# Reordering the opening of a fused attention and mixture-of-experts kernel: an earlier weight load, split scaling of the first tiles, up products ahead of transposes

## The chip, the cores and the metric

The kernel runs on the eight cores of one Trainium2 chip, each with its own copy of the program and its own share of the data; the cores do not exchange anything. The time is the device time of the slowest core in microseconds. Each core has TensorE (PE, matrix products), VectorE (DVE), ScalarE (ACT), GpSimd (POOL) and SyncE (SP), which here only starts DMAs. Each engine works through its own list in order, and semaphores tie the lists together.

## The reference

For x of shape (8, 1024, 256), eight sequences of 1024 tokens:

```python
xn = _layernorm(x, axis=-1)
x = x + attn(xn, q, k, log_decay, norm_weight, o_w) + ffn(xn, w_gate, w1, w2, w3, sw1, sw2, sw3, expert_bias)

# attn: a linear recurrence per head, lam = sigmoid(log_decay)
S = lam * S + kh[:, None] * v_t[None, :]        # v = xn
o_t = einsum('hd,bhdv->bhv', qh, S)             # so o = (q.k per head) * e,  e_t = lam * e_{t-1} + xn_t
o = o * rsqrt(mean(o * o) + 1e-6) * norm_weight
return o @ o_w.T

# ffn: router over all 8192 tokens, top 2 of 8 experts inside the 2 best of 4 groups
scores = softmax(xf @ w_gate.T);  weights, topk_idx = ...
h = silu(grouped(routed_in, w1)) * grouped(routed_in, w3);  routed_out = grouped(h, w2)
shared = (silu(xf @ sw1.T) * (xf @ sw3.T)) @ sw2.T
out = shared.at[flat_idx].add(routed_out)       # flat_idx holds expert numbers 0..7, so only rows 0..7 get routed sums
```

## The kernel before, in words

Core c owns sequence c. It computes attention and the shared expert for its own 1024 tokens, and the router for all 8192 tokens, since the routed sum of its one extra row depends on how all tokens are grouped. The order on each engine is written out by hand; nothing is rescheduled.

**Own x.** The own sequence comes in four parts of 256 tokens (two tiles of 128 tokens each): `own_in[0]` to `own_in[3]`. SP issues these four loads, then the up weights `wup` (512 KB), then seven pieces of `xt` (1 MB each, all tokens transposed), then the down and output weights. For each part DVE runs `layer_norm(i)` (statistics, mean, variance), POOL runs `token_scale(i)` (`rstd` by a power, then `shift`), and the two tiles are scaled into `xn`: parts 0 and 1 by ACT, parts 2 and 3 by DVE (`normalize`). PE turns each part with `transposes(i)` (four 128x128 transposes). When both parts of a half are turned, ACT copies the half from PSUM with `copy_x` into `xnt` (two copies). `xnt` feeds three things: the shared expert's up products on PE (`up_part(i, m, n)`, 128x512 products, two passes each in fp32, `xnt_ready`), the router products of the own tokens (`route_own`), and the recurrence `scan(i)` on DVE, one scan of 512 tokens for each of two channel halves.

**The router.** For each piece of `xt`, PE makes `route_x(j)` (products with the gate weights) and `route_squares(j)` (sums of squares); the latter needs `squares(j)` from ACT, a square of 128x2048 elements. After both scans DVE squares e (`e_squares`), and PE sums that in `route_mean_squares`, between `route_x(3)` and `route_squares(3)`.

**The row.** One row of eight tokens (`row`) is normalized apart: DVE takes its statistics, POOL its `row_rstd` and `row_shift`, ACT scales it into `row_n`, and PE transposes that ahead of `route_x(2)`.

**Small values.** `qk` (q times k) goes through a product with `heads` on PE (`p_qk`, the sum over each head) into `c_col`. The column mean of the gate weights (`p_wg`) is copied to `top` and taken off the gate weights in `wgx`. `keep_clock(n)` makes n products of ones that nobody reads.

ACT's order around the change, which the change leaves as it is apart from the tiles it scales:

```python
            copy_x(0)
            copy_x(1)
            squares(1)
            act.wait_ge(row_step, 6)
            A.activation(row_n[:, :], row[:, :], ACT.Identity, bias=row_shift[:, :], scale=row_rstd[:, :])\
                .then_inc(row_norm, 1)
            silu(0, 0)
            squares(2)
            squares(3)
```

After this opening PE works through the rest of the router, the output and down products, and at the end the routed rows.

Of the kernel before, what the change touches and what calls it, by code (L numbers as in the profile page):

```python
# [42 lines left out]
S_Q, S_K, S_NW, S_LD, S_EB, S_WG = 0, 2, 4, 6, 8, 16  # L43
S_END = S_WG + KC * EO
OWN_TILES = NT * TT


def build(nc, x_t, x_own, x_row, small, w_up, w_down, w_o, w1, w2, w3, identity, consts, out_own, out_row):
# [13 lines left out]
    with ctx:  # L62
# [190 lines left out]
        @block.sync  # L253
        def _(sp):

            for i in range(OWN_PARTS):
                sp.dma_start(own[:, OT * i:OT * i + OT, :], x_ov[i]).then_inc(own_in[i], 16)
            sp.dma_start(wup[:, :, :], w_up.rearrange("p (k n) -> p k n", k=KC)).then_inc(up_in, 16)
            for i, (at, n) in enumerate(PIECES):
                sp.dma_start(xt[:, :, at:at + n], piece(at)).then_inc(xt_in[i], 16)  # L260
            sp.dma_start(wdn[:, :, :], w_down.rearrange("p (k n) -> p k n", k=KC)).then_inc(down_in, 16)
            sp.dma_start(wo[:, :, :], w_o.rearrange("p (k n) -> p k n", k=KC)).then_inc(o_in, 16)

            sp.wait_ge(xt_in[-1], 16)
            sp.wait_ge(x_routed, 3)
            sp.wait_ge(sq_ready, 3)
            for k in range(KC):
                sp.dma_start(w1_sb[:, k, :, :], w1[k].rearrange("p (g h) -> p g h", g=E)).then_inc(w1_in, 16)
            for k in range(KC):
                sp.dma_start(w3_sb[:, k, :, :], w3[k].rearrange("p (g h) -> p g h", g=E)).then_inc(w3_in, 16)  # L270
            sp.wait_ge(sq_routed, 5)
            sp.dma_start(w2_sb, w2.rearrange("h (g d) -> h g d", g=E)).then_inc(w2_in, 16)
            for i in range(OWN_PARTS):
                sp.wait_ge(y_ready, max(i, 1))
                sp.dma_start(out_v[i], own[:, OT * i:OT * i + OT, :]).then_inc(stored, 16)
            sp.wait_ge(row_done, 1)
            sp.dma_start(out_row, row_y[0:P:SLOT, :]).then_inc(stored, 16)
            sp.wait_ge(stored, 16 * (OWN_PARTS + 1))

        @block.gpsimd  # L280
        def _(pool):
# [21 lines left out]

            for i in range(OWN_PARTS):
                token_scale(i)
            G.memset(ws[:, :, 3 * E:SLOT], 0.0).then_inc(zeros_set, 1)
            pool.wait_ge(row_step, 4)
            G.tensor_tensor(row_rstd[:, :], row_var[:, :], power[0:E, :], ALU.pow).then_inc(row_step, 1)
            pool.wait_ge(row_step, 5)
            G.tensor_tensor(row_shift[:, :], row_neg[:, :], row_rstd[:, :], ALU.mult).then_inc(row_step, 1)  # L310
            pool.wait_ge(ms_read, 1)
            G.tensor_tensor(rms[:, :], rms[:, :], power[:, :].to_broadcast([P, OWN_TILES]), ALU.pow).then_inc(rms_ready, 1)
            pool.wait_ge(row_silu, 2)
# [16 lines left out]
        def _(act):  # L330
# [38 lines left out]
            A.activation(lam[:, :], par[:, S_LD:S_LD + KC], ACT.Exp, scale=-1.0).then_inc(decay_exp, 1)  # L369
            for i in range(OWN_PARTS // 2):  # L370
                act.wait_ge(ln_ready, i + 1)
                for t in range(OT * i, OT * i + OT):
                    A.activation(xn[:, t, :], own[:, t, :], ACT.Identity, bias=shift[:, t:t + 1],  # L373
                                 scale=rstd[:, t:t + 1]).then_inc(xn_ready[i], 1)
            copy_x(0)
            copy_x(1)
            squares(1)
# [76 lines left out]
        def _(dve):  # L454
# [9 lines left out]
            def layer_norm(i):  # L464
                at = slice(OT * i, OT * i + OT)
                dve.wait_ge(own_in[i], 16)
                for t in range(OT * i, OT * i + OT):
                    V.bn_stats(stats[:, t, :], own[:, t, :]).then_inc(stat_step, 1)
                dve.wait_ge(stat_step, 2 * OT * i + OT)
                for t in range(OT * i, OT * i + OT):  # L470
                    V.bn_aggr(mean_var[:, t, :], stats[:, t, :]).then_inc(stat_step, 1)
                dve.wait_ge(stat_step, 2 * OT * i + 2 * OT)
                V.tensor_scalar(var_eps[:, at], mean_var[:, at, 1], LN_EPS, None, ALU.add).then_inc(ln_stats, 1)
                V.tensor_scalar(neg_mean[:, at], mean_var[:, at, 0], -1.0, None, ALU.mult).then_inc(ln_stats, 1)
# [223 lines left out]
            V.memset(ones[:, :], 1.0).then_inc(ones_set, 1)  # L698
            V.memset(avg[:, :], 1.0 / DIM).then_inc(ones_set, 1)
            V.memset(ones_b[:, :], 1.0).then_inc(ones_set, 1)  # L700
            dve.wait_ge(small_in, 16)
            done(V.tensor_tensor(qk[:, :], par[:, S_Q:S_Q + KC], par[:, S_K:S_K + KC], ALU.mult))
            layer_norm(0)
            dve.wait_ge(decay_exp, 1)
            done(V.tensor_scalar(lam[:, :], lam[:, :], 1.0, None, ALU.add))
            done(V.reciprocal(lam[:, :], lam[:, :]))
            layer_norm(1)
            layer_norm(2)
            layer_norm(3)

            def normalize(i):
                dve.wait_ge(ln_ready, i + 1)
                for t in range(OT * i, OT * i + OT):
                    V.tensor_scalar(xn[:, t, :], own[:, t, :], rstd[:, t:t + 1], shift[:, t:t + 1], ALU.mult, ALU.add)\
                        .then_inc(xn_ready[i], 1)

            normalize(2)
            dve.wait_ge(zeros_set, 4)
            dve.wait_ge(gate_mean, 1)
            done(V.tensor_copy(top[:, 0:EO], p_wg))  # L720
            for k in range(KC):
                done(V.tensor_tensor(wgx_blocks[:, k, :, 0:EO], wg[:, k, :].unsqueeze(1).to_broadcast([P, SLOTS, EO]),
                                     top[:, 0:EO].unsqueeze(1).to_broadcast([P, SLOTS, EO]), ALU.subtract))
            normalize(3)
            dve.wait_ge(row_in, 16)
            V.bn_stats(row_stats[:, :], row[:, :]).then_inc(row_step, 1)
            dve.wait_ge(row_step, 1)
# [1 line left out]
            dve.wait_ge(row_step, 2)  # L729
            V.tensor_scalar(row_var[:, :], row_mv[:, 1:2], LN_EPS, None, ALU.add).then_inc(row_step, 1)  # L730
            V.tensor_scalar(row_neg[:, :], row_mv[:, 0:1], -1.0, None, ALU.mult).then_inc(row_step, 1)
            dve.wait_ge(qk_sum, 1)
            done(V.tensor_copy(c_col[:, :], p_qk))
            done(V.tensor_copy(own_one_b[:, :], own_one))
            V.tensor_tensor(c_sq[:, :], c_col[:, :], c_col[:, :], ALU.mult).then_inc(params, 1)
            V.tensor_tensor(o_scale[:, :], c_col[:, :], par[:, S_NW:S_NW + KC], ALU.mult).then_inc(params, 1)
            scan(0)
            scan(1)
            dve.wait_ge(params, 2)
            e_squares()  # L740
# [86 lines left out]
        def _(pe):  # L827
# [98 lines left out]
            for k in range(KC):  # L926
                last = T.matmul(p_wg, avg[:, :], wg[:, k, :], start=(k == 0), stop=(k == KC - 1))
            last.then_inc(gate_mean, 1)
            keep_clock(6)
            pe.wait_ge(ident_in, 16)  # L930
            transposes(0)
            transposes(1)
            keep_clock(3)
            pe.wait_ge(up_in, 16)
            pe.wait_ge(xnt_ready, 1)
            up_part(0, 0, 0, [0])
            transposes(2)
            pe.wait_ge(xnt_ready, 2)
            up_part(0, 0, 0, [1])
            transposes(3)  # L940
            pe.wait_ge(setup, 6)
            up_part(0, 0, 1)
            pe.wait_ge(cst_in, 16)
            T.matmul(p_qk, heads, qk[:, :], start=True, stop=True).then_inc(qk_sum, 1)
            pe.wait_ge(xnt_ready, 4)
            route_own(range(4), True)
            route_x(1)
            route_squares(1)
            pe.wait_ge(setup, 7)
            up_part(0, 1, 0)  # L950
            pe.wait_ge(row_norm, 1)
            for k in range(KC):
                last = T.transpose(p_row[:, k * E:k * E + E], row_n[:, k * P:(k + 1) * P], ident[0:E, 0:E])
# [232 lines left out]
```

## Time and profile before

| | |
|---|---|
| time, median of 3 runs | 85.11 us (84.68 to 86.1) |
| profiled execution, its own time | 84.5 us |
| span of its slowest core (core 7) | 82.7 us; the other cores 81.5 to 82.6 us |
| PE busy | 73.9 us, 89% of the span |
| DVE, ACT, POOL busy | 58.0, 46.4, 9.8 us |
| chain that ended last, by engine | PE 59%, DVE 22%, DMA 6% |
| DMA | 13.96 MB, mean 169 GB/s |

The span is counted from the first to the last instruction on the slowest core; 1.8 us of the execution lie outside it. Times inside the trace count from the start of that span. Matmul ends are modelled, so the spacing of starts tells more than the length of one.

### The profile page before, as it was taken

To read this page: it belongs to the slowest core of one execution; us is meant where nothing else is said; L and a number is where in the kernel's file an instruction comes from. 1 tells how busy PE (TensorE), PEld (TensorE's weight loads), DVE (VectorE), ACT (ScalarE), POOL (GpSimd) and SP (SyncE) were. 2 spreads that over 40 slices of the span, in tenths; PEclk is the share of its full clock that TensorE was granted. 3 is DMA by queue.
4 is the path that set the end of the run, shared out by engine and by line. 5 is a ranking of instruction groups with operands and counts; after the bars stand their busy time and mean duration, and the time that the engine had idled before them with its cause. 6 is when DMAs were issued, how large, how long until landed. Compare 5 with 4: busy or idle time off the path is not lost.

```text
span 82.7 us, 1890 instructions; the slowest of 8 cores (81.5 to 82.7 us)
## 1 busy us (share of the span) xinstructions
PE 73.9 (89%) x742; PEld 47.7 (58%) x742; DVE 58.0 (70%) x197; ACT 46.4 (56%) x65; POOL 9.8 (12%) x30
## 2 busy tenths in 40 slices
PE   3999499999979999999999999996995949999880
PEld 3998376553634544535538882784883716656560
DVE  2078993299993689999998999995029286599710
ACT  0335552999923999960856924267200993858000
POOL 6005763000000006100002000024000000000000
PEclk9999999999999999999999999999999999999999
DMA  0899999999999998799998000000000000003730
GB/s 17 213 213 271 340 301 277 333 353 366 359 315 317 349 307 320 183 256 234 285 291 309 8 0 0 0 0 0 8 0 4 0 0 0 0 0 109 279 135 1
DMA packets 4681, 13.96 MB, mean 169 GB/s; under 512 B 568, under 2 KB 832, under 8 KB 4544
## 3 DMA queue, kind: packets, MB, share of 16 engines
q1 hardware_dynamic: 4216, 13.63, 53.2%
q10 hardware_dynamic: 456, 0.21, 1.0%
q8 instruction: 6, 0.10, 0.5%
q14 instruction: 3, 0.02, 0.1%
HBM read 12.79 MB, written 1.05 MB: 167 GB/s over the span
## 4 chain that ended last, share of the span: by engine, by line
PE 59%; DVE 22%; DMA 6%; issue 3%; ACT 3%; POOL 2%; POOLq 0%; SPq 0%; DVEq 0%
PE pair L842 16%; PE pair L899 15%; PE pair L854 10%; DMA own<-x_own 6%; DVE e_sb L483 6%; DVE xt L516 3%; PE pair L1064 3%; PE pair L1050 3%; DVE own L496 2%; PE pair L1006 2%; DVE own L493 2%; PE pair L1024 2%; PE pair L833 2%; PE pair L921 1%; PE pair L1075 1%
## 5 line engine op out<-in xcount | busy, mean ns | idle before, releaser
L842 PE MATMUL pair<-xnt,wup 128*128 128x512 f32 x32 | 16.0, 611 | 0.0
L921 PE MATMUL pair<-ones 128*128 128x128 f32 x54 | 9.0, 327 | 1.3 <-DVE ones_b L700 1.3
L451 ACT ACTIVATE xt<-pair 128x1024 f32<-128x1024 f32 x8 | 8.1, 1025 | 2.6 <-PE pair L1064 2.6
L921 PEld LDWEIGHTS pair<-ones 128*128 128x128 f32 x54 | 8.2, 236 | 1.5 <-DVE ones_b L700 1.3
L842 PEld LDWEIGHTS pair<-xnt,wup 128*128 128x128 f32 x32 | 5.3, 189 | 5.0 <-issue 4.9
L899 PE MATMUL pair<-wdn,xn 128*128 128x256 f32 x32 | 8.1, 391 | 0.0
L899 PE MATMUL pair<-wo,e_sb 128*128 128x256 f32 x32 | 7.7, 382 | 0.0
L350 ACT ACTIVATE sq_b<-xt 128x2048 f32<-128x2048 f32 x4 | 7.4, 1902 | 0.0
L854 PE MATMUL pair<-xt,wgx 128*32 128x256 f32 x112 | 7.4, 382 | 0.0
L899 PEld LDWEIGHTS pair<-wdn,xn 128*128 128x128 f32 x32 | 5.7, 190 | 1.6 <-issue 0.8
L899 PEld LDWEIGHTS pair<-wo,e_sb 128*128 128x128 f32 x32 | 5.9, 190 | 0.9 <-issue 0.2
L1064 PE MATMUL pair<-a_blk,ws_tr_sb 128*128 128x512 f32 x16 | 5.6, 440 | 0.8 <-DVE ws_tr_sb L795 0.8
L350 ACT ACTIVATE sq<-xt 128x2048 f32<-128x2048 f32 x3 | 5.6, 1906 | 0.0
L854 PEld LDWEIGHTS pair<-xt,wgx 128*32 128x32 f32 x112 | 3.3, 109 | 3.4 <-issue 1.5
L1075 PE MATMUL pair<-xt,ws 128*32 128x128 f32 x128 | 4.9, 278 | 0.1
L795 DVE CAST ws_tr_sb<-pair 128x512 fp32r<-128x512 f32 x3 | 2.1, 691 | 3.5 <-PE pair L1050 3.5
L361 ACT ACTIVATE l_sb<-pair 128x512 f32<-128x512 f32 x2 | 1.2, 598 | 5.9 <-PE pair L854 5.9
L1075 PEld LDWEIGHTS pair<-xt,ws 128*32 128x32 f32 x128 | 3.1, 109 | 2.2 <-ACT xt L451 1.1
L854 PE MATMUL pair<-sq_b,wsq 128*32 128x256 f32 x64 | 4.2, 380 | 0.0
L413 ACT ACTIVATE xt<-pair 128x512 f32<-128x512 f32 x3 | 1.8, 598 | 3.7 <-PE pair L899 3.7
L373 ACT ACTIVATE xn<-own,shift,rstd 128x256 f32<-128x256 f32 x4 | 2.2, 595 | 3.0 <-POOL shift L302 3.0
L1050 PE MATMUL pair<-ident,ws 128*128 128x128 f32 x16 | 2.5, 279 | 1.4 <-DVE ws L790 1.4
(178 smaller groups left out, 128.5 us busy)
## 6 DMA issues: line engine op xcount, KB each, us to landing
xt<-x_t SPq DMA_DIRECT2D x7, 1024.0 KB, 17.4
xt<-w SPq DMA_DIRECT2D x4, 512.0 KB, 7.0
own<-x_own SPq DMA_DIRECT2D x4, 256.0 KB, 5.5
sq<-w SPq DMA_DIRECT2D x1, 1024.0 KB, 11.4
out_own<-own SPq DMA_DIRECT2D x4, 256.0 KB
wup<-w_up SPq DMA_DIRECT2D x1, 512.0 KB, 7.7
wdn<-w_down SPq DMA_DIRECT2D x1, 256.0 KB, 20.8
wo<-w_o SPq DMA_DIRECT2D x1, 256.0 KB, 17.7
```

The source lines that it names most:

```text
L350: A.activation(sq_of[a][:, :, h * HALF:h * HALF + HALF], xt[:, :, HALF * j:HALF * j + HALF], ACT.Square).then_inc(sq_ready, 1)
L373: A.activation(xn[:, t, :], own[:, t, :], ACT.Identity, bias=shift[:, t:t + 1], scale=rstd[:, t:t + 1]).then_inc(xn_ready[i], 1)
L451: A.activation(s_rows[:, n % ROW_BUFS, :], z[n % 2][:, :], ACT.Silu).then_inc(row_act_ready, 1)
L483: V.tensor_tensor_scan(e_sb[:, k, TILE * i:TILE * i + TILE], lam[:, k:k + 1].to_broadcast([P, TILE]), xnt[:, i, k, :], start, ALU.mult, AL ...
L516: V.scalar_tensor_tensor(e_sq[:, k, :], e_sb[:, k, :], c_sq[:, k:k + 1], e_sb[:, k, :], ALU.mult, ALU.mult).then_inc(esq_ready, 1)
L842: last = T.matmul(up[i][2 * m + n], wup[:, k, cols], xnt[:, i, k, :], start=(k == 0), stop=(k == KC - 1))
L854: last = T.matmul(to[:, halves, :], w[:, SLOT * slot:SLOT * slot + SLOT], groups[:, c, halves, :], start=(start and j == 0), stop=(stop an ...
L899: last = T.matmul(bank_of[:, t * DIM:(t + 1) * DIM], rows_of(t, k), w[:, k, :], start=(k == 0), stop=(k == KC - 1))
L921: T.matmul(bank[6][:, 0:P], ones[:, :], ones[:, :], start=True, stop=True)
L1050: last = T.transpose(p_wst[:, j * P:(j + 1) * P], ws[:, t:t + 4, :].rearrange("p t r -> p (t r)"), ident)
L1064: last = T.matmul(z[n % 2][:, j * TILE:(j + 1) * TILE], ws_t[q][:, at * P:(at + 1) * P], a_blk[:, :, :].rearrange("p t h -> p (t h)"), sta ...
L1075: last = T.matmul(p_acc[SLOT * c:SLOT * c + SLOT, :], ws[:, 8 * n + j, :], s_rows[:, n % ROW_BUFS, j * HID:(j + 1) * HID], start=(n == 0 a ...
```

## The change

SP issues the up weights after the second part of own x instead of after the fourth. Of parts 0 and 1 ACT scales the first tile only, and DVE the second, from mean and `rstd` without `shift`; `normalize` now waits for `rstd` alone. DVE's list is written anew: `layer_norm(2)` and `layer_norm(3)` come after the small values and between the `normalize` calls, `c_col` is copied before `normalize(3)`, and `scan(0)` follows directly, ahead of the row's statistics. POOL clears `ws` after the row's two operations instead of before. On PE, filler products drop from 6 to 2 ahead of `transposes(0)`, and one is put between `transposes(0)` and `transposes(1)`; both halves of the first up product, the head sum `p_qk` and the second up product come ahead of `transposes(2)`; `route_own` is cut in two; and `up_part(0, 1, 0)` moves ahead of the router products.

```diff
+QK_SETUP, TOP_SETUP, WGX_SETUP, C_SETUP = 1, 4, 6, 7
...
             for i in range(OWN_PARTS):
+                if i == 2:
+                    sp.dma_start(wup[:, :, :], w_up.rearrange("p (k n) -> p k n", k=KC)).then_inc(up_in, 16)
                 sp.dma_start(own[:, OT * i:OT * i + OT, :], x_ov[i]).then_inc(own_in[i], 16)
-            sp.dma_start(wup[:, :, :], w_up.rearrange("p (k n) -> p k n", k=KC)).then_inc(up_in, 16)
...
-                for t in range(OT * i, OT * i + OT):
-                    A.activation(xn[:, t, :], own[:, t, :], ACT.Identity, bias=shift[:, t:t + 1],
-                                 scale=rstd[:, t:t + 1]).then_inc(xn_ready[i], 1)
+                t = OT * i
+                A.activation(xn[:, t, :], own[:, t, :], ACT.Identity, bias=shift[:, t:t + 1],
+                             scale=rstd[:, t:t + 1]).then_inc(xn_ready[i], 1)
...
+            layer_norm(0)
+            layer_norm(1)
+            normalize(0, [1])
             dve.wait_ge(small_in, 16)
             done(V.tensor_tensor(qk[:, :], par[:, S_Q:S_Q + KC], par[:, S_K:S_K + KC], ALU.mult))
-            layer_norm(0)
+            normalize(1, [1])
             dve.wait_ge(decay_exp, 1)
...
-            layer_norm(1)
-            layer_norm(2)
-            layer_norm(3)
...
             done(V.tensor_copy(top[:, 0:EO], p_wg))
+            layer_norm(2)
             for k in range(KC):
...
+            normalize(2)
+            layer_norm(3)
+            dve.wait_ge(qk_sum, 1)
+            done(V.tensor_copy(c_col[:, :], p_qk))
             normalize(3)
+            scan(0)
             dve.wait_ge(row_in, 16)
...
-            keep_clock(6)
+            keep_clock(2)
             pe.wait_ge(ident_in, 16)
             transposes(0)
+            keep_clock(1)
             transposes(1)
             keep_clock(3)
             pe.wait_ge(up_in, 16)
             pe.wait_ge(xnt_ready, 1)
             up_part(0, 0, 0, [0])
-            transposes(2)
             pe.wait_ge(xnt_ready, 2)
             up_part(0, 0, 0, [1])
+            pe.wait_ge(cst_in, 16)
+            pe.wait_ge(setup, QK_SETUP)
+            T.matmul(p_qk, heads, qk[:, :], start=True, stop=True).then_inc(qk_sum, 1)
+            pe.wait_ge(setup, TOP_SETUP)
+            up_part(0, 0, 1)
+            transposes(2)
+            pe.wait_ge(setup, WGX_SETUP)
+            route_own(range(2), True)
             transposes(3)
-            pe.wait_ge(setup, 6)
-            up_part(0, 0, 1)
-            pe.wait_ge(cst_in, 16)
-            T.matmul(p_qk, heads, qk[:, :], start=True, stop=True).then_inc(qk_sum, 1)
+            pe.wait_ge(setup, C_SETUP)
+            up_part(0, 1, 0)
             pe.wait_ge(xnt_ready, 4)
-            route_own(range(4), True)
+            route_own(range(2, 4), True)
             route_x(1)
             route_squares(1)
-            pe.wait_ge(setup, 7)
-            up_part(0, 1, 0)
             pe.wait_ge(row_norm, 1)
```

PE's list of before, from the first half of the first up product to the squares of the first piece. Transposes are the rows from `ident,xn`, up products those from `xnt,wup`, `route_own` the row from `xnt,wgx`:

```order
L842 MATMUL pair2<-xnt,wup 128x512
L833 MATMUL pair1<-ident,xn 128x128 x4
L842 MATMUL pair2<-xnt,wup 128x512
L833 MATMUL pair1<-ident,xn 128x128 x4
L842 MATMUL pair2<-xnt,wup 128x512 x2
L944 MATMUL pair3<-qk,cst 128x2
L863 MATMUL pair3<-xnt,wgx 32x256 x8
L854 MATMUL pair3<-xt,wgx 32x256 x8
L854 MATMUL pair3<-sq,wsq 32x256 x8
L842 MATMUL pair3<-xnt,wup 128x512 x2
```

The same stretch of PE's list now:

```order
L847 MATMUL pair2<-xnt,wup 128x512 x2
L947 MATMUL pair3<-qk,cst 128x2
L847 MATMUL pair2<-xnt,wup 128x512 x2
L838 MATMUL pair1<-ident,xn 128x128 x4
L868 MATMUL pair3<-xnt,wgx 32x256 x4
L838 MATMUL pair1<-ident,xn 128x128 x4
L847 MATMUL pair3<-xnt,wup 128x512 x2
L868 MATMUL pair3<-xnt,wgx 32x256 x4
L859 MATMUL pair3<-xt,wgx 32x256 x8
L859 MATMUL pair3<-sq,wsq 32x256 x8
```

The transposes of parts 2 and 3 moved behind the head sum and the second up product, those of part 3 also behind half of `route_own`, and the third up product moved ahead of the router products.

DVE's list of before, from the scaling of the last part to the second scan (`row_stats` to `row_neg` are the row's statistics, the rows into `e_sb` the scans):

```order
L714 TENSOR_SCALAR xn<-own,rstd,shift 128x256 x2
L726 BN_STATS row_stats<-row 8x6
L728 BN_AGGR row_mv<-row_stats 8x2
L730 TENSOR_SCALAR row_var<-row_mv 8x1
L731 TENSOR_SCALAR row_neg<-row_mv 8x1
L733 COPY c_col<-pair 128x2
L734 CAST own_one_b<-cst 128x8
L735 TENSOR_TENSOR c_sq<-c_col 128x2
L736 TENSOR_TENSOR o_scale<-c_col,par 128x2
L483 SCALAR_TENSOR_TENSOR e_sb<-lam,xnt 128x512 x2
L483 SCALAR_TENSOR_TENSOR e_sb<-lam,e_sb,xnt 128x512 x2
```

The same stretch of DVE's list now:

```order
L729 COPY c_col<-pair 128x2
L707 TENSOR_SCALAR xn<-own,mean_var,rstd 128x256 x2
L485 SCALAR_TENSOR_TENSOR e_sb<-lam,xnt 128x512 x2
L733 BN_STATS row_stats<-row 8x6
L735 BN_AGGR row_mv<-row_stats 8x2
L737 TENSOR_SCALAR row_var<-row_mv 8x1
L738 TENSOR_SCALAR row_neg<-row_mv 8x1
L740 CAST own_one_b<-cst 128x8
L741 TENSOR_TENSOR c_sq<-c_col 128x2
L742 TENSOR_TENSOR o_scale<-c_col,par 128x2
L485 SCALAR_TENSOR_TENSOR e_sb<-lam,e_sb,xnt 128x512 x2
```

The first scan and the copy of `c_col` moved ahead of the row's statistics, which now stand between the two scans.

## Rows read from the trace of the kernel before

**Rows 1.** The page: busy us and share; granted clock in 40 slices.
```profile
PE 73.9 (89%) x742; PEld 47.7 (58%) x742; DVE 58.0 (70%) x197; ACT 46.4 (56%) x65; POOL 9.8 (12%) x30
...
PEclk9999999999999999999999999999999999999999
```

**Rows 2.** The chain that ended last: start us, us, what.
```profile
1.18 5.28 DMA own<-x_own
...
8.95 1.10 ACT xn L373 x2
...
18.94 2.48 DVE e_sb L483 x2
...
21.50 2.49 DVE xt L516 x2
```

**Rows 3.** Timeline of PE, 10 to 27 us: start, us, what, idle before.
```profile
10.09 0.66 PE L833 MATMUL pair<-ident,xn 128*128 128x128 f32 x4 [1.07 <-ACT xn L373]
...
13.54 0.60 PE L833 MATMUL pair<-ident,xn 128*128 128x128 f32 x4
13.98 1.88 PE L842 MATMUL pair<-xnt,wup 128*128 128x512 f32 x4
...
15.91 1.07 PE L863 MATMUL pair<-xnt,wgx 128*32 128x256 f32 x16
16.79 1.05 PE L854 MATMUL pair<-xt,wgx 128*32 128x256 f32 x16
...
21.65 1.05 PE L854 MATMUL pair<-sq_b,wsq 128*32 128x256 f32 x16
22.51 1.05 PE L854 MATMUL pair<-xt,wgx 128*32 128x256 f32 x16
24.04 1.07 PE L871 MATMUL pair<-xt,wsq 128*32 128x256 f32 x16 [0.48 <-DVE xt L516]
...
25.91 1.13 PE L842 MATMUL pair<-xnt,wup 128*128 128x512 f32 x2
```

**Rows 4.** Timeline of ACT, 13 to 27 us.
```profile
13.96 1.09 ACT L342 ACTIVATE xnt<-pair 128x512 f32<-128x512 f32 x2 [2.30 <-PE pair L833]
14.93 1.91 ACT L350 ACTIVATE sq<-xt 128x2048 f32<-128x2048 f32 x1
16.73 0.59 ACT L379 ACTIVATE row_n<-row,row_shift,row_rstd 8x256 f32<-8x256 f32 x1
...
19.13 3.70 ACT L350 ACTIVATE sq_b<-xt 128x2048 f32<-128x2048 f32 x2
...
26.11 0.60 ACT L361 ACTIVATE l_sb<-pair 128x512 f32<-128x512 f32 x1 [2.79 <-PE pair L854]
```

**Rows 5.** SP's issue of the up weights, and its time to landing.
```profile
2.57 0.43 SPq L258 DMA_DIRECT2D wup<-w_up  x1
...
wup<-w_up SPq DMA_DIRECT2D x1, 512.0 KB, 7.7
```

**Rows 6.** Timeline of DVE and POOL, 6 to 17 us.
```profile
6.55 0.76 DVE L468 BATCH_NORM_STATS2 stats<-own 128x6 f32<-128x256 f32 x2 [0.23 <-DMA own<-x_own]
...
7.77 0.75 DVE L468 BATCH_NORM_STATS2 stats<-own 128x6 f32<-128x256 f32 x2
7.94 0.69 POOL L299 TENSOR_TENSOR rstd<-var_eps,power 128x2 f32<-128x2 f32 x1 [0.83 <-DVE neg_mean L474]
...
10.19 0.73 DVE L714 TENSOR_SCALAR xn<-own,rstd,shift 128x256 f32<-128x256 f32 x2
...
11.04 0.42 DVE L722 TENSOR_TENSOR wgx<-par,top 128x18 f32<-128x18 f32 x2
...
12.27 0.41 DVE L726 BATCH_NORM_STATS2 row_stats<-row 8x6 f32<-8x256 f32 x1
...
13.82 0.18 POOL L310 TENSOR_TENSOR row_shift<-row_neg,row_rstd 8x1 f32<-8x1 f32 x1
...
16.56 2.34 DVE L483 TENSOR_TENSOR_SCAN e_sb<-lam,xnt 128x512 f32<-128x512 f32 x2
```

More of the change, by code:

```diff
@@ L305, in _ @@
                 token_scale(i)
-            G.memset(ws[:, :, 3 * E:SLOT], 0.0).then_inc(zeros_set, 1)
             pool.wait_ge(row_step, 4)
@@ L310, in _ @@
             G.tensor_tensor(row_shift[:, :], row_neg[:, :], row_rstd[:, :], ALU.mult).then_inc(row_step, 1)
+            G.memset(ws[:, :, 3 * E:SLOT], 0.0).then_inc(zeros_set, 1)
             pool.wait_ge(ms_read, 1)
@@ L700, in _, with normalize @@
             V.memset(ones_b[:, :], 1.0).then_inc(ones_set, 1)
+            def normalize(i, tiles=range(OT)):
+                dve.wait_ge(rstd_step, i + 1)
+                for t in tiles:
+                    n = OT * i + t
+                    V.tensor_scalar(xn[:, n, :], own[:, n, :], mean_var[:, n, 0:1], rstd[:, n:n + 1],
+                                    ALU.subtract, ALU.mult).then_inc(xn_ready[i], 1)
+            layer_norm(0)
+            layer_norm(1)
+            normalize(0, [1])
             dve.wait_ge(small_in, 16)
             done(V.tensor_tensor(qk[:, :], par[:, S_Q:S_Q + KC], par[:, S_K:S_K + KC], ALU.mult))
-            layer_norm(0)
+            normalize(1, [1])
             dve.wait_ge(decay_exp, 1)
@@ L706, in _ @@
             done(V.reciprocal(lam[:, :], lam[:, :]))
-            layer_norm(1)
-            layer_norm(2)
-            layer_norm(3)
[L711 to L717, printed above, removed]
             dve.wait_ge(zeros_set, 4)
@@ L731, in _ @@
             V.tensor_scalar(row_neg[:, :], row_mv[:, 0:1], -1.0, None, ALU.mult).then_inc(row_step, 1)
-            dve.wait_ge(qk_sum, 1)
-            done(V.tensor_copy(c_col[:, :], p_qk))
+            dve.wait_ge(cst_in, 16)
             done(V.tensor_copy(own_one_b[:, :], own_one))
@@ L736, in _ @@
             V.tensor_tensor(o_scale[:, :], c_col[:, :], par[:, S_NW:S_NW + KC], ALU.mult).then_inc(params, 1)
-            scan(0)
             scan(1)
```

## The prediction

> **What bounds the kernel now.** I read the page first: PE is busy for 89% of the span, at a granted clock that the rows show at full speed (2.4 GHz) throughout [rows 1]. So what counts is when PE's real work begins and where it stops. The chain of waits gives the beginning: the second part of own x lands at 1.18 + 5.28 = 6.46 us, and after its statistics, POOL's power and ACT's two tiles PE starts transposing it at 10.09, after a hole of 1.07 us [rows 2, 3]. From there PE's timeline has one more hole before 26 us: the sums of squares of e start at 24.04, 0.48 us late, behind DVE's squares of e [rows 2, 3]. Third, ACT: it idles until PE has transposed part 3, then copies, squares, scales the row, and squares two pieces without a gap (13.96 to 19.13 + 3.70 = 22.83), and rests 2.79 us only after that [rows 4]. Its first `sq_b` half ends at 19.13 + 1.85 = 20.98, and PE takes it at 21.65 [rows 3, 4]: slack of 0.67 us at most. That is the number to keep in mind, since the change makes part 3's transposes later.
>
> **Part 1: the first tiles.** Today ACT scales both tiles of part 1 from 8.95 in 1.10 us [rows 2]. One tile is half, so ACT is done at about 9.52. DVE's tile waits for POOL's `rstd`, which ends at 7.94 + 0.69 = 8.63, and takes half of the 0.73 of a pair: done by about 9.05 [rows 6]. The transposes of part 1 start at about 9.59 instead of 10.09: **-0.50 us**. For part 0 nothing is won, because DVE scales its tile only after part 1's statistics, from 7.77 to about 8.15 [rows 6], and PE waits for both tiles. The fewer filler products cost nothing while the hole they leave does not slow the clock (a rival, below).
>
> **Part 2: the weight load.** `wup` landed at 2.57 + 7.7 = 10.27 [rows 5], a little ahead of its first product, which also needs ACT's copy of the transposes; an earlier landing alone gives **0**. It pushes parts 2 and 3 back. Three transfers, 1 MB in all, landed between 6.46 and 10.27, so 0.75 MB puts part 2 at about 9.3 and part 3 at 10.3. DVE comes to part 2 at about 9.65 (second tile until 9.05, then three small operations of about 0.2 each, by the 0.42 for two [rows 6]), so the cover is 0.3 us. The bounds are 0 and, if a landing is as late as 10.0, +0.35 on all that follows on DVE.
>
> **Part 3: DVE's new order.** From the start of a part's statistics to the end of its `rstd` are 8.63 - 6.55 = 2.08 us [rows 6]. Part 2: 9.65 + 2.08 = 11.73 (the two `wgx` operations, 0.42, fit into that wait), two tiles until 12.5. Part 3: 12.5 + 2.08 = 14.6, two tiles until 15.38. PE had part 3 waiting for its turn before; now DVE delivers it at 15.38. The first scan then runs from 15.38 to 17.72 (2.34 us [rows 6]) instead of from 16.56. But the row's statistics now stand behind it. From their start to the end of POOL's `row_shift` are 14.00 - 12.27 = 1.73 us [rows 6], so `row_shift` comes at 17.72 + 1.73 = **19.45** instead of 14.00. POOL's clearing of `ws`, now behind that, has no reader near. The second scan follows the vector part of the row's work (about 0.9, an estimate: half of the 1.73) and three small operations (about 0.35): 18.97, against 18.94 now [rows 2]. So e's squares end near 24.0 as before, and the early first scan gains **0**.
>
> **Part 4: PE's new order.** Ahead of part 3's transposes (13.54 now) come the second up product with the head sum (13.98 to 15.91: 1.93) and half of `route_own` (half of 16.79 - 15.91: 0.44) [rows 3]. With the 0.50 from part 1 that makes 13.54 + 1.93 + 0.44 - 0.50 = **15.41**, which happens to meet DVE's 15.38. So part 3 is transposed 1.87 us later.
>
> **Part 5: who is late next.** ACT's list is in order and its two copies wait for part 3. They start at 13.96 + 1.87 = 15.83; the square of the first piece goes from 16.80 to 18.71 [rows 4]. PE reaches the products of that square at about 19.1, so nothing is lost there. Then ACT wants to scale the row at 16.73 + 1.87 = 18.60, but the row's shift is there at 19.45 only: ACT waits, and everything behind (a table load, a silu, the two `sq_b` halves) is queued behind that wait. The row starts at 19.47, 2.74 later than the 16.73 of now, and the first `sq_b` half ends at 20.98 + 2.74 = 23.72. PE, 0.50 ahead, comes to it at 21.15 and stands until 23.77, **2.12 us** later than the 21.65 of now. Some of this is got back: between the following products and the sums of e's squares PE lost 24.04 - 22.51 - 0.86 = 0.67 us (0.86 being the spacing 22.51 - 21.65) [rows 3], and this wait is over when PE gets there, at about 25.5. The second half is ready at 23.72 + 1.85 = 25.6, before PE's 26.4.
>
> **The sum:** +2.12 - 0.67 = **+1.45 us** from 26 us on. Behind that, ACT's rest of 2.79 us shrinks to about 1.4, so it copies the logits right behind PE again, DVE too waits for PE there, and everything shifts together: the rest of the kernel keeps its length. The profiled execution of 84.5 us (82.7 of span and 1.8 around it) becomes 85.95. That execution lies 0.6 under the median of the runs; on the median the same sum is 85.11 + 1.45 = 86.56, and I say **86.5 us**. Bounds of the sum: without any wait for the row (0.87 less) it is about +0.6; with part 2 landing at 10.0 it is about +1.8.
>
> **A rule beside it.** What the rows show of the clock: it stays at full speed over the hole of 1.07 us [rows 1, 3]; a hole of 2.4 us, as I expect here between about 21.3 and 23.8, no row shows. The Trainium skill, page "TensorE: Matmul & The Clock Gate", Part 1, "What's actually happening", says that the throttled state is the default and "activity releases the throttle". By that rule PE's new hole, or the one left by the missing filler, could set TensorE back to 1.2 GHz; by the rows so far the sum stands as above. It is the first rival.
>
> **Rivals.** (a) *The clock falls in the new hole.* If PE's 2.4 us of waiting drop the clock to the lower of its two levels, the work behind it runs at half speed until the clock returns. The four groups of route products behind the hole are about 4 x 0.86 = 3.4 us; at half clock they cost at most 3.4 more, and half of that, 1.7, is my middle: +3.2 in all, 88.3 us. For it: no hole of that length stands in the trace before 26 us. Against: the 1.07 us hole did nothing to the clock, and PE works without a stop up to the new one. It decides from any drop of PEclk between 20 and 28 us.
> (b) *Not slower: ACT is not late.* If ACT got its two copies and the row soon enough that the first `sq_b` half ends by about 22, PE would next be held by e's squares at 24.0, as now; the change would then be worth 0, 85.1 us. It cannot be much better, since all of the 0.50 won at the start runs into that same wait, unless DVE's chain also is shorter by some tenths: 84.6. For it: the 15.4 is a sum of some ten short steps, and each tenth too many in it goes straight into ACT's start and into the row. Against: the copies ahead of that square in ACT's list need part 3, and both PE's own order and DVE's `normalize(3)` put it past 15 us; two separate chains would have to be shorter than I count.
> (c) *The change doesn't do what it says*: the first tiles come no earlier, since part 1's landing and POOL's power are untouched. Then the 0.50 is 0; but the later steps hang on ACT, whose start is DVE's 15.4 as well as PE's, so it costs under 0.5: 86.5 to 87.0, inside my range.
>
> **How the numbers follow.** The forecast, ACT late behind part 3 and the row, gets 0.62, with its own range from +0.6 to +2.2: 85.7 to 87.3. (a) gets 0.16, (b) 0.17, (c) 0.05. About 2% (1.7 us) is what a measurement of this kernel can tell from no change. The forecast's +1.45 lies just under that, so about two thirds of it and nearly all of (b) count as within 2%: 0.42 + 0.10 + 0.03 = 0.55. Slower: 0.20 from the forecast, all of (a) and the rest of (c): 0.38. Faster is a corner of (b): 0.07. The range reaches from (b)'s 84.7 to just short of (a)'s middle, 88.0.
>
> **What would show it.** Right: transposes of part 3 at about 15.4 us; ACT's row scaling behind an idle of about 0.75 us that POOL's `row_shift` ends; a hole on PE of 2 to 2.6 us ahead of the `sq_b` products that ACT ends, and no hole ahead of the sums of e's squares; the first up product after those squares at about 27.4 instead of 25.91 [rows 3]. Wrong: `sq_b` products that start before 22.5, a row scaling that doesn't wait, e's squares that end well before 24, or a PEclk under 9 around 24 us. What would make it wrong: landings other than in order of issue, or an ACT order that differs from the list.

## The result

The change made the kernel slower: 88.86 us (88.75 to 89.27, 4 runs) against 85.6 for the kernel before in the same runs, a ratio of 1.0492 [1.0465, 1.052]. The prediction was 86.5 with a range up to 88.0, so the measured time lies 0.9 us outside it. This ratio and all below leave out disturbed executions (of the kernel before, in the later runs, the longer ones, in which a core or two showed a mean clock of 0.98), so 1.0492 is more than 88.86 / 85.6.

The profiled execution took 89.27 us, its slowest core, core 3, 87.5. The first view of after is the page with its clock line, the second the spans of two of the cores and their mean granted clocks:

```profile
PE 76.5 (87%) x736; PEld 48.4 (55%) x736; DVE 58.4 (67%) x199; ACT 45.4 (52%) x63; POOL 10.4 (12%) x30
...
PEclk9999999999995799999999999999999999999999
```

```profile
core 3: 87.5 us, clock 0.980
...
core 7: 85.0 us, clock 0.999
```

Against [rows 1] PE is busy for 2.6 us more with six instructions less, and two slices have a 5 and a 7 where all were 9. Next, the windows of PE on core 3: length, PE's busy time and count, granted clock, DMA share and GB/s.

```profile
21.00:24.60 3.60, 2.00 (x28) 1.00 1.03 344
24.60:26.30 1.70, 0.83 (x16) 0.99 0.97 292
26.30:29.70 3.40, 3.40 (x40) 0.50 1.02 339
29.70:33.00 3.30, 3.30 (x28) 1.00 0.98 306
```

The clock is at full speed (2.4 GHz) up to 26.3 us, at half (1.2 GHz) for 3.4 us, and back. Seven of the eight cores have one such stretch: six behind a PE hole of 2.06 to 2.42 us that ends between 23 and 26 us; core 1 in the opening, at 11.0, behind a hole of 2.13 us that ended at 9.1. Core 7 had a hole of 2.42 us too and kept its clock; it is the core that shows the rest of the change without the fall. PE's timeline of core 3 after, with the row that answers to each of [rows 3]:

```profile
9.56 0.66 PE L838 MATMUL pair<-ident,xn 128*128 128x128 f32 x4 [0.52 <-ACT xn L375]
...
14.51 0.60 PE L838 MATMUL pair<-ident,xn 128*128 128x128 f32 x4
15.04 1.06 PE L868 MATMUL pair<-xnt,wgx 128*32 128x256 f32 x8
16.62 0.66 PE L838 MATMUL pair<-ident,xn 128*128 128x128 f32 x4 [0.53 <-DVE xn L707]
...
25.47 1.21 PE L859 MATMUL pair<-sq_b,wsq 128*32 128x256 f32 x16 [2.42 <-ACT sq_b L352]
26.43 1.95 PE L859 MATMUL pair<-xt,wgx 128*32 128x256 f32 x16
28.14 1.81 PE L876 MATMUL pair<-xt,wsq 128*32 128x256 f32 x16
...
30.75 1.13 PE L847 MATMUL pair<-xnt,wup 128*128 128x512 f32 x2
```

The first of these transposes is part 1, the second part 2, the third part 3. Part 3 comes at 16.62 instead of 13.54, the `sq_b` products start at 25.47 instead of 21.65, and behind them groups that took 1.05 take up to 1.95. ACT's timeline, the answer to [rows 4]:

```profile
17.09 1.08 ACT L344 ACTIVATE xnt<-pair 128x512 f32<-128x512 f32 x2 [5.98 <-PE pair L838]
18.06 1.91 ACT L352 ACTIVATE sq<-xt 128x2048 f32<-128x2048 f32 x1
21.11 0.60 ACT L381 ACTIVATE row_n<-row,row_shift,row_rstd 8x256 f32<-8x256 f32 x1 [1.14 <-POOL row_shift L311]
...
23.52 3.70 ACT L352 ACTIVATE sq_b<-xt 128x2048 f32<-128x2048 f32 x2
```

ACT now waits 1.14 us for the row's shift, and its first `sq_b` half is done 4.4 us later than before. And DVE's and POOL's, the answer to [rows 6]:

```profile
10.80 0.75 DVE L470 BATCH_NORM_STATS2 stats<-own 128x6 f32<-128x256 f32 x2 [1.20 <-DMA own<-x_own]
...
15.83 0.74 DVE L707 TENSOR_SCALAR xn<-own,mean_var,rstd 128x256 f32<-128x256 f32 x2 [0.82 <-POOL rstd L301]
...
16.48 2.33 DVE L485 TENSOR_TENSOR_SCAN e_sb<-lam,xnt 128x512 f32<-128x512 f32 x2
...
19.82 2.45 DVE L485 TENSOR_TENSOR_SCAN e_sb<-lam,e_sb,xnt 128x512 f32<-128x512 f32 x2
20.26 0.82 POOL L311 TENSOR_TENSOR row_shift<-row_neg,row_rstd 8x1 f32<-8x1 f32 x1
```

DVE waits 1.20 us for part 2 of own x, and `row_shift`, 0.18 us before, takes 0.82 beside the second scan, whose first half ends at the same time. From the first up product after the squares on, everything is 4.84 us later (30.75 for 25.91 [rows 3]), which is the whole difference of the two spans, 87.5 - 82.7 = 4.8.

### The profile page after: what moved, and what is told of

It reads as the page before. It is cut to its first block, busy times and chain, and to the rows that moved or that the text cites. A ratio compares the mean times of both kernels' runs of the same rounds, so it can differ in the third digit from the quotient of the medians.

```text
span 87.5 us, 1880 instructions; the slowest of 8 cores (85.0 to 87.5 us)
## 1 busy us (share of the span) xinstructions
PE 76.5 (87%) x736; PEld 48.4 (55%) x736; DVE 58.4 (67%) x199; ACT 45.4 (52%) x63; POOL 10.4 (12%) x30
## 3 DMA queue, kind: packets, MB, share of 16 engines
HBM read 12.79 MB, written 1.05 MB: 158 GB/s over the span
## 4 chain that ended last, share of the span: by engine, by line
PE 53%; DVE 18%; DMA 10%; ACT 6%; POOL 4%; issue 3%; SPq 1%; POOLq 0%; DVEq 0%
PE pair L904 14%; PE pair L859 13%; PE pair L847 11%; DMA own<-x_own 10%; PE pair L1073 3%; DVE e_sb L485 3%; PE pair L1059 3%; DVE own L498 2%; PE pair L1015 2%; ACT sq_b L352 2%; DVE own L495 2%; PE pair L1033 2%; PE pair L876 2%; DVE xn L707 2%; DVE stats L470 2%
## 5 line engine op out<-in xcount | busy, mean ns | idle before, releaser
L859 PE MATMUL pair<-xt,wgx 128*32 128x256 f32 x112 | 9.2, 419 | 0.0
L470 DVE BATCH_NORM_STATS2 stats<-own 128x6 f32<-128x256 f32 x8 | 3.0, 417 | 5.0 <-DMA own<-x_own 5.0
L859 PEld LDWEIGHTS pair<-xt,wgx 128*32 128x32 f32 x112 | 3.8, 117 | 3.6 <-issue 2.1
L344 ACT ACTIVATE xnt<-pair 128x512 f32<-128x512 f32 x4 | 2.2, 594 | 6.5 <-PE pair L838 6.5
L859 PEld LDWEIGHTS pair<-sq_b,wsq 128*32 128x32 f32 x64 | 2.0, 114 | 4.9 <-ACT sq_b L352 2.9
```

What stands on the lines that cost most here:

```text
L344: A.activation(xnt[:, i, k, :], tp[i][k], ACT.Copy).then_inc(xnt_ready, 1)
L859: last = T.matmul(to[:, halves, :], w[:, SLOT * slot:SLOT * slot + SLOT], groups[:, c, halves, :], start=(start and j == 0), stop=(stop an ...
```

## The experiments

My theory after the result: the row's statistics behind the first scan make ACT late, ACT makes the hole on PE, and the hole drops the clock. Rivals: the clock falls because the opening has fewer filler products; the lateness comes from part 2, which now lands behind the up weights; or it comes from PE's own new order. "Before" and "after" name the two kernels; all ratios are to the kernel before.

**The hole filled.** In after, products that nobody reads go into the hole, 14 in the first kernel and 7 in the second:

```diff
-            def keep_clock(n):
+            def keep_clock(n, to=6):
...
-                    T.matmul(bank[6][:, 0:P], ones[:, :], ones[:, :], start=True, stop=True)
+                    T.matmul(bank[to][:, 0:P], ones[:, :], ones[:, :], start=True, stop=True)
...
             route_x(2)
+            keep_clock(14, 0)
```

> The changed kernel with 14 unread products of ones on PE between the second route_x and the sq_b products, that is inside the hole of 2.4 us. Theory M (the hole lets the clock fall): the stretch of 3.4 us at half clock behind the hole is gone on most cores, the sq_b products still start at about 25 us, and the time falls by about 1.7 us, from 1.049 of the kernel before to about 1.03. Rival F (the clock falls because the opening has fewer filler products): the half-clock stretch stays, and the time with it, 1.049.

With 14: 1.0403 [1.0351, 1.0456]. No core shows half clock any more, but the filler outlasts the wait: on core 3 it ran from 22.54 for 3.39 us, and the `sq_b` products started at 25.86, some 1.3 us later than ACT's half allowed. So the second kernel took half as much (`keep_clock(7, 0)`).

> The changed kernel with 7 unread products of ones in the hole ahead of the sq_b products instead of 14, so that they end before ACT's half is ready. Theory M: the sq_b products start when ACT's half is ready, as in the changed kernel (14 products held them up by 0.9 to 1.3 us), and the clock holds in most executions: about 1.029. If the clock falls nevertheless, 1.049.

With 7: 1.0291 [1.0268, 1.0313], clock 0.999 to 1.000 on every core. PE's timeline of core 3 there:

```profile
22.44 1.83 PE L926 MATMUL pair<-ones 128*128 128x128 f32 x14
24.93 1.07 PE L859 MATMUL pair<-sq_b,wsq 128*32 128x256 f32 x16 [0.66 <-ACT sq_b L352]
```

A wait of 0.66 us is left, the groups behind it take 1.07 again, and the opening, with its fewer filler products, was as in after. So the fall costs 1.0492 - 1.0291 = 0.020, or 1.7 us, and the hole sets it off; the opening's filler is out as the cause on the six cores that fell behind this hole. Whether it is the cause of core 1's fall in the opening, behind the hole of 2.13 us, was not tried. The Trainium skill, page "TensorE: Matmul & The Clock Gate", Part 1, "What's actually happening", says that "activity releases the throttle"; this pair of runs agrees: 0.50 of the clock behind a hole of 2.42 us, 1.00 with products in it.

**The row first.** In after, the block of row statistics goes back ahead of the last tiles and the first scan:

```diff
             done(V.tensor_copy(c_col[:, :], p_qk))
-            normalize(3)
-            scan(0)
             dve.wait_ge(row_in, 16)
             V.bn_stats(row_stats[:, :], row[:, :]).then_inc(row_step, 1)
...
             V.tensor_scalar(row_neg[:, :], row_mv[:, 0:1], -1.0, None, ALU.mult).then_inc(row_step, 1)
+            normalize(3)
+            scan(0)
```

> The changed kernel with the row's statistics on DVE ahead of the scaling of part 3, so ahead of the first scan. Theory M: ACT no longer waits for the row (1.14 us of idle before gone), sq_b products start about 1.1 us earlier, at about 24.3, and the hole shrinks to about 1.3 us; the clock may then hold, so 1.1 to 2.8 us less: 1.036 to 1.016. POOL's row_shift now falls beside the first scan: if a scan holds POOL, it ends with the first scan's first half and lasts well over 0.18 us, without harm. Rival W (the late landings behind the weight load are all of the loss): no change, 1.049.

1.0148 [1.0107, 1.0189]. ACT no longer waits for the row, the hole is 1.28 us on every core, and the clock holds on all eight. This one move gives back 0.034, 2.9 us; against the filled hole, where the clock holds too, it is 1.0291 - 1.0148 = 0.014, 1.2 us. DVE's, POOL's and ACT's timelines of core 2 there:

```profile
15.60 2.32 DVE L485 TENSOR_TENSOR_SCAN e_sb<-lam,xnt 128x512 f32<-128x512 f32 x2
15.84 2.09 POOL L311 TENSOR_TENSOR row_shift<-row_neg,row_rstd 8x1 f32<-8x1 f32 x1
...
19.57 0.58 ACT L381 ACTIVATE row_n<-row,row_shift,row_rstd 8x256 f32<-8x256 f32 x1
```

POOL's 8x1 operation ends with the scan, 2.09 us after its start, and it costs nothing here, since ACT wants it at 19.57 only.

**The weights last again.** In after, `wup` is issued behind all four own parts:

```diff
-                if i == 2:
-                    sp.dma_start(wup[:, :, :], w_up.rearrange("p (k n) -> p k n", k=KC)).then_inc(up_in, 16)
                 sp.dma_start(own[:, OT * i:OT * i + OT, :], x_ov[i]).then_inc(own_in[i], 16)
+            sp.dma_start(wup[:, :, :], w_up.rearrange("p (k n) -> p k n", k=KC)).then_inc(up_in, 16)
```

> The changed kernel with the up weights loaded behind all four parts of own x, as before. Theory M: part 2 lands at about 7.4, DVE's chain is no longer late, part 3 is transposed at about 15.4 instead of 16.6, so 1.2 us less; the hole stays 2.4 us long and the clock still falls: about 1.035. Rival W (the landings are all of the loss): 1.00.

1.0416 [1.034, 1.0493]. Part 2 lands at 6.5 to 7.7 us, as before the change, yet part 3 is transposed at 15.5 to 16.6 us where I expected 15.4, hardly earlier than on the seven cores of after that kept their clock until then (15.3 to 16.6): PE itself is not ready for it. The holes are 1.28 to 1.98 us, and only the two cores with the longest (1.97 and 1.98) fell to half clock, so the slowest core gained little, and the interval overlaps that of after. Windows of PE on one of the two:

```profile
26.00:29.40 3.40, 3.40 (x40) 0.50 0.98 325
```

**Both together**, the row first and the weights last:

> The changed kernel with both of these: up weights behind own x, and the row's statistics ahead of the scaling of part 3. Theory M: part 3 transposed at 15.4, no wait for the row, first sq_b half at about 22.9, hole about 1.7 us, sums of e's squares without a wait; without a fall of the clock +0.6 us on the kernel before, 1.007, with it 1.027. What is left is then PE's order alone. Rival O (PE's new order is harmless): 0.99 to 1.00.

1.0149 [1.010, 1.0197], as with the row alone. Once the row is first, the weights' place is worth nothing on balance. Early parts don't help where PE's list gates part 3: on PE's timeline of core 7 there, 9.51 for part 1, 16.15 for part 3, 6.64 us, where the prediction had 5.82 (15.41 - 9.59). And the late weights now cost something, since the first up product comes earlier than in the kernel before: four of the eight cores wait for them, 0.38 to 1.03 us. PE's timeline of core 6:

```profile
10.52 1.98 PE L846 MATMUL pair<-xnt,wup 128*128 128x512 f32 x4 [1.03 <-DMA wup<-w_up]
```

**PE's order alone.** The kernel before with only PE's list of after, and filler as before:

```diff
             up_part(0, 0, 0, [0])
-            transposes(2)
             pe.wait_ge(xnt_ready, 2)
             up_part(0, 0, 0, [1])
-            transposes(3)
...
+            up_part(0, 0, 1)
+            transposes(2)
+            route_own(range(2), True)
+            transposes(3)
+            up_part(0, 1, 0)
...
-            route_own(range(4), True)
+            route_own(range(2, 4), True)
```

> The kernel before with PE's new order alone (filler products, DVE, ACT, POOL and SP as before). By what the runs so far show, part 3 is transposed 6.5 us after part 1 instead of 3.45, so at about 16.6 us; ACT's copies and squares shift by 3.0 us, the row is there in time, the sq_b products start at about 24.1 instead of 21.65 behind a hole of about 1.3 us, the clock holds, and 0.67 us of the wait for e's squares is got back: +1.7 us, 1.020. By the prediction's price for half of route_own (0.44 us) it would be +1.1 us, 1.013. Rival O (the order is harmless, the loss is DVE's and the loads'): 1.00.

1.0197 [1.0145, 1.0248], the clock whole. It gives the price of PE's list by itself, and it shows where it lies; PE's timeline of core 1:

```profile
10.57 0.66 PE L834 MATMUL pair<-ident,xn 128*128 128x128 f32 x4 [1.16 <-ACT xn L374]
...
16.05 1.06 PE L864 MATMUL pair<-xnt,wgx 128*32 128x256 f32 x8
17.04 0.66 PE L834 MATMUL pair<-ident,xn 128*128 128x128 f32 x4
```

Half of `route_own`, eight records, fills 16.05 to 17.04: 0.99 us, where all sixteen fill 0.88 in [rows 3] (15.91 to 16.79). Half of the column groups take as long as all of them.

**`route_own` whole.** The kernel with both moves again, and the two halves joined behind the third up product:

```diff
             transposes(2)
-            pe.wait_ge(setup, WGX_SETUP)
-            route_own(range(2), True)
             transposes(3)
...
-            route_own(range(2, 4), True)
+            route_own(range(4), True)
```

> The kernel with weights behind own x and the row ahead of the scaling of part 3, and besides with route_own in one piece behind the third up product, so that part 3's transposes follow part 2's at once. If half of route_own costs as much as the whole (about 1.06 us ahead of part 3), part 3 is transposed about 0.9 us earlier (then DVE's scaling of part 3 at about 15.2 is the next bound), sq_b products 0.9 us earlier, and the time falls from 1.015 to 1.004. If the half costs 0.44, the gain is under 0.4 us: 1.010 to 1.015.

1.0080 [1.0053, 1.0107], 0.007 or 0.6 us under the kernel with the cut where I expected 0.9, and the whole one takes what a half took. On four cores PE now waits 0.29 to 0.32 us for DVE's part 3. PE's timeline of core 0:

```profile
16.06 0.66 PE L837 MATMUL pair<-ident,xn 128*128 128x128 f32 x4 [0.32 <-DVE xn L706]
...
18.36 1.07 PE L867 MATMUL pair<-xnt,wgx 128*32 128x256 f32 x16
```

**The weights' move alone**, in the kernel before:

```diff
+                if i == 2:
+                    sp.dma_start(wup[:, :, :], w_up.rearrange("p (k n) -> p k n", k=KC)).then_inc(up_in, 16)
                 sp.dma_start(own[:, OT * i:OT * i + OT, :], x_ov[i]).then_inc(own_in[i], 16)
-            sp.dma_start(wup[:, :, :], w_up.rearrange("p (k n) -> p k n", k=KC)).then_inc(up_in, 16)
```

> The kernel before with the up weights loaded ahead of parts 2 and 3, and nothing else. Theory M: part 2 lands at 9.5 to 10.5 instead of 7.4, DVE scales it 2 us later, and PE waits about 0.9 us ahead of the transposes of part 2; all behind that shifts: 1.007 to 1.015. Rival H (the landing is hidden): 1.00.

1.019 [1.013, 1.0251], a bit more than I expected. Part 2 lands at 8.8 to 10.2 us, DVE waits up to 2.34 us for it, and PE up to a microsecond for its tiles (core 1):

```profile
13.41 0.66 PE L834 MATMUL pair<-ident,xn 128*128 128x128 f32 x4 [1.01 <-DVE xn L715]
```

So the move costs where nothing else delays part 3, and is hidden where PE's new order does. In this profile core 6 fell to half clock in the opening, behind a hole of 1.37 us, and is 0.6 us longer than the next core; the two other executions behind the ratio have one such core as well (mean clock 0.98), 0.5 and 0.8 us longer than the next. Less 0.6 us the ratio would be about 1.012, inside the expected range. Core 5 had a hole of 1.37 us too and kept its clock, so whether the move brings the fall is not shown.

**The scan held back.** In after, the second scan waits until `row_shift` is done, so that no scan runs beside it:

```diff
+            dve.wait_ge(row_step, 6)
             scan(1)
```

> The changed kernel with one more wait: the second scan on DVE starts only when POOL's two operations on the row are done. Theory M (a scan keeps POOL from starting or ending its operation): row_shift takes 0.18 us instead of 0.82, ACT scales the row 0.64 us earlier, the hole on PE shrinks from 2.4 to about 1.8 us, and e's squares come about 0.7 us later, without harm. With the clock falling as before 1.041, without a fall 1.02. Rival (row_shift is slow by itself there): it still takes 0.82, and the time is 1.049 or a little more.

1.0284 [1.0217, 1.0351]. Timelines of POOL and DVE, core 0:

```profile
19.42 0.18 POOL L311 TENSOR_TENSOR row_shift<-row_neg,row_rstd 8x1 f32<-8x1 f32 x1
19.63 2.46 DVE L485 TENSOR_TENSOR_SCAN e_sb<-lam,e_sb,xnt 128x512 f32<-128x512 f32 x2 [0.57 <-POOL row_shift L311]
```

`row_shift` is back at 0.18 us on every core. A wait of 0.57 us on DVE saves 1.0492 - 1.0284 = 0.021, 1.8 us: the row comes 0.64 earlier, the holes shrink to 1.33 to 1.91 us, and seven of the eight cores keep their clock. The eighth had a hole of 1.91, and so had one that kept it.

**The early scan alone.** The kernel before, with the first scan ahead of `c_col`'s copy but behind the row's statistics:

```diff
+            scan(0)
             dve.wait_ge(qk_sum, 1)
             done(V.tensor_copy(c_col[:, :], p_qk))
...
-            scan(0)
             scan(1)
```

> The kernel before with the first scan moved ahead of the copy of c_col, behind the row's statistics, and nothing else. Theory M: the first scan starts at about 13.2 instead of 16.6, the second at about 16.6 instead of 18.9, e's squares end about 2.3 us earlier, the wait of 0.48 us ahead of their sums on PE is gone: -0.66 us, 0.992. Rival: 1.00, if PE meets ACT's second sq_b half or another wait there instead.

0.9948 [0.9925, 0.9972]. The first scan starts at about 13 us, and the wait ahead of the sums of e's squares (0.48 in [rows 3]) is gone. POOL's `row_rstd` is stretched to 2.52 us by the scan, but ACT wants the row later than that. In the profiled execution one core fell to half clock in the opening, behind a hole of 1.65 us.

**Split and early scan.** The kernel before, with the first tiles of parts 0 and 1 scaled by both engines, the early scan, part 3 scaled ahead of `wgx`, and part 3's transposes right behind part 2's:

```diff
+            layer_norm(0)
+            layer_norm(1)
+            normalize(0, [1])
...
+            normalize(1, [1])
             layer_norm(2)
             layer_norm(3)
...
+            scan(0)
             dve.wait_ge(qk_sum, 1)
...
-            transposes(2)
             pe.wait_ge(xnt_ready, 2)
             up_part(0, 0, 0, [1])
+            transposes(2)
             transposes(3)
```

> The kernel before with only those ideas of the change that the account says should pay, put where they hold nothing up: the first two parts scaled by ACT and DVE together, part 3's transposes directly behind part 2's and ahead of the second up product, the row's statistics ahead of the first scan, and the first scan as soon as part 3 is scaled. Loads, filler products and route_own as before. Theory M: transposes of part 1 at about 9.6 (-0.5 us), sq_b products about 0.5 us earlier than before without a hole, e's squares 1.5 to 2 us earlier so that the sums of squares wait for nothing (-0.66 us): about -1.1 us, 0.987. Rival N (PE's opening is bound by something not yet seen): 1.00.

0.9974 [0.9953, 0.9995], less than expected. My reading is that the two tiles that DVE takes over push its later work back, while PE asks for part 3 earlier; the two were not tried apart. PE's and ACT's timelines of core 2:

```profile
13.66 0.66 PE L835 MATMUL pair<-ident,xn 128*128 128x128 f32 x4 [0.49 <-DVE xn L705]
```

```profile
17.68 0.60 ACT L379 ACTIVATE row_n<-row,row_shift,row_rstd 8x256 f32<-8x256 f32 x1 [0.67 <-POOL row_shift L310]
```

**One tile and the early scan.** So only part 1's second tile goes to DVE, behind part 2's statistics:

```diff
-                for t in range(OT * i, OT * i + OT):
+                for t in range(OT * i, OT * i + OT - i):
...
             layer_norm(2)
+            normalize(1, [1])
             layer_norm(3)
...
+            scan(0)
             dve.wait_ge(qk_sum, 1)
...
-            scan(0)
             scan(1)
```

> The kernel before with the first scan moved up as in the run before, and with the second tile of part 1 alone scaled by DVE, behind the statistics of part 2 (part 0 stays with ACT, so DVE gets one tile more and not two). Theory M: ACT's tile of part 1 ends 0.5 us earlier, PE's transposes of part 1 start at about 9.6 where they started at 10.1, DVE has parts 2 and 3 scaled in time (by about 11.3 and 12.6, against PE's 11.7 and 13.0), the row is there when ACT wants it, and all behind that comes 0.5 us earlier on top of the scan's gain: 0.987 to 0.990. Rival N: DVE's extra tile makes part 2 or 3, or the row, late again, as in the run with both tiles: 0.995 to 0.998.

0.9887 [0.9864, 0.9911], 83.92 us: as expected, and faster than both kernels. On core 1, the slowest, PE's transposes of part 1 start 10.09 - 7.04 = 3.05 us after that part's statistics, where the kernel before took 10.09 - 6.55 = 3.54 [rows 3, 6]: the tile's 0.5 us. PE comes to e's squares without a wait, and POOL's shift of the row is ready at 16.79, ahead of ACT's 16.82. Timelines of DVE, PE and POOL:

```profile
7.04 0.75 DVE L468 BATCH_NORM_STATS2 stats<-own 128x6 f32<-128x256 f32 x2 [0.57 <-DMA own<-x_own]
```

```profile
10.09 0.65 PE L834 MATMUL pair<-ident,xn 128*128 128x128 f32 x4 [0.20 <-ACT xn L373]
...
23.41 1.05 PE L872 MATMUL pair<-xt,wsq 128*32 128x256 f32 x16
```

```profile
16.61 0.18 POOL L310 TENSOR_TENSOR row_shift<-row_neg,row_rstd 8x1 f32<-8x1 f32 x1
```

## Why the prediction was wrong, step by step

**Part 1, right.** The transposes of part 1 start at 9.56 on core 3, predicted 9.59; part 1 had landed there at 6.4, much as in [rows 2]. The fewer filler products were priced at nothing unless the clock fell; on core 1 it did fall behind a hole there, and their share in that is not shown.

**Part 2, mis-sized.** "Part 2 at about 9.3", bound 10.0: it landed at 10.7 on core 3 and 9.1 to 10.7 over the cores. I had scaled the landing by bytes alone; with the weights behind all parts the same kernel has it at 6.5 to 7.7, so the weights ahead of it cost some 3 us. On core 3 this delays all of DVE by 1.2 us (statistics at 10.80 for 9.65, part 3 scaled at 16.57 for 15.38). The 0 for an earlier landing of the weights fails too: with the first up product moved ahead, weights issued last keep PE waiting up to 1.03 us (the run with both moves).

**Part 3, right in its chain, one term off.** The row's statistics behind the scan make ACT wait, 1.14 us for 0.87. But `row_shift` was taken at its 0.18 us of before and lasted 0.82: +0.64. That it is the scan's doing is shown by the run that holds the scan back. The early scan gained 0 here, as said.

**Part 4, one term off, hidden on core 3.** "Half of `route_own` (0.44)" takes 1.0, so PE was ready for part 3 at 16.09, not 15.41. On core 3 DVE came 0.53 us later still, so part 3 was transposed at 16.62, 1.21 late, by the landing; with an early landing PE's own 0.6 is what counts, as the run with whole `route_own` shows.

**Part 5, right in kind.** The hole is 2.42 us, ended by ACT's `sq_b` (predicted 2 to 2.6), and e's squares no longer end a wait. That its length fits is partly luck: PE came to it at 25.47 - 2.42 = 23.05 where I had 21.15, and ACT's half, done at 23.52 + 1.85 = 25.37 for 23.72, was late by nearly as much. The `sq_b` products start at 25.47 for 23.77: +1.70, which is the 1.2 of the late part 3 and the 0.64 of `row_shift`, less some tenths.

**The step that failed: that the clock holds.** The sum let "everything" shift together, with the clock at full speed as over the hole of 1.07 us. Rival (a), given 0.16, came true instead. From the `sq_b` products to ACT's copy of the logits core 7, which kept its clock, needs 3.79 us, core 3 5.48: +1.69, which is the 1.7 that I had priced for the rival. I had it as the middle between 0 and 3.4, so the fit is luck; what the rows show is 3.4 us at half clock, half of which is lost. The run with seven products in the hole gives the same 1.7 another way.

**The sum.** +1.45 as predicted, +1.70 from the two mis-sized terms, +1.69 from the clock: 4.84. The spans of the two profiled executions differ by 87.5 - 82.7 = 4.8. This execution is the longest of its kernel; the ratio of 1.0492 is about 4.2 us, so the typical one has some tenths less of these terms. Either term alone on top of the forecast gives about 88.3, just past the range's 88.0. The clock I had priced only on top of the forecast as it stood; of the other I had priced +0.35 for a late landing and nothing for a longer `row_shift`, and all came together.

What stays open is why holes of like length (1.91 or 2.42 us) drop the clock on one core and not on another.

## What to carry to other kernels

Before an operation is moved behind a long one, follow every reader of its result to the engine that sets the end: here eight numbers behind a scan cost more than all the moved products. Price a new hole on PE by what it does to the clock too, and test it with a few unread products in it, sized to end before the wait does. Put tiny GpSimd operations where no long VectorE scan runs, and don't cut products that lie on different column groups by group.

## What the runs showed of the hardware

**A short GpSimd operation that starts beside a VectorE scan can last as long as the scan.** `row_shift` takes 0.18 us alone, 0.82 and 2.09 us beside one; `row_rstd` takes 0.55 alone and 2.52 beside one, of which 0.35 lie behind the scan's end. The Trainium skill, page "SBUF — State Buffer", "Terms", says that VectorE and GpSimd arbitrate for one pair of ports, held for the full instruction. In after this agrees: `row_shift` ends with the scan's first half. In the kernel with the row first it was held through both halves (15.84 + 2.09 against 15.60 + 2.32), so more than one instruction; why the two differ was not tried. Not every operation was held: in after `row_rstd`, begun 0.18 us ahead of the second scan, kept its 0.55, and the clearing of `ws`, which only writes, took 0.51 beside that scan's second half.

**Products that write different 32-column groups run beside each other**: to the next start it is 0.99 us for `route_own`'s eight records on two groups, and 0.86 to 0.88 for sixteen on all four.

**Holes of PE of 1.37 to 2.42 us were followed by 3.4 us at half clock on some cores**: 1.37, 1.65 and 2.13 us in the opening, 1.91 to 2.42 later. Their like did not always do it: 1.37 (another core of the same execution) and 1.42 (the kernel with the row first) in the opening, 1.91 and 2.42 later kept the clock on some cores. None up to 1.85 in the later place did it.
